# Router logits from the transposed sum, a rewritten slot chain, and bias products moved ahead of the experts

**Profiler page.** One profiled execution on the slowest core, in us unless ns is written; L12 is line 12 of the kernel. 1 busy time (PEld: TensorE's weight loads), 2 busy tenths in 40 slices (PEclk: granted clock), 3 DMA queues, 4 the chain that ended last, 5 costly groups with the idle time before them and its releaser, 6 DMA issues.

```text
span 442.0 us, 7572 instructions
## 1 busy us (share of the span) xinstructions
PE 393.4 (89%) x2048; PEld 272.0 (62%) x2048; DVE 238.3 (54%) x1110; ACT 131.4 (30%) x338; POOL 125.3 (28%) x134
## 2 busy tenths in 40 slices
PE   3999999999999999999999745999999999999500
PEld 1444544545445445454687633999999999989500
DVE  5763264373562663633867865454554554776622
ACT  1011201312012112011122220556656656645300
POOL 2000000006742060150334313000000057777773
PEclk9999999999999999999999956899999999999955
DMA  8999999999999797898811993499999999999832
GB/s 312 404 386 426 429 426 427 425 429 425 424 406 312 277 317 293 285 325 282 292 52 59 377 391 102 140 297 303 286 291 300 295 386 391 401 395 400 282 96 60
DMA packets 51501, 139.31 MB, mean 315 GB/s; under 512 B 6929, under 2 KB 15634, under 8 KB 42258
## 3 DMA queue, kind: packets, MB, share of 16 engines
q1 hardware_dynamic: 38162, 113.82, 69.4%
q10 hardware_dynamic: 9216, 16.78, 10.5%
q0 software_dynamic: 4096, 8.40, 5.4%
HBM read 115.90 MB, written 23.07 MB: 314 GB/s over the span
## 4 chain that ended last, share of the span: by engine, by line
PE 80%; DVE 7%; DMA 6%; POOL 3%; issue 2%; POOLq 0%; ACT 0%; SPq 0%; DVEq 0%
PE acc L688 37%; PE bank L806 13%; PE bank L816 12%; PE acc L696 7%; PE bank L799 3%; DMA adj_sb<-w_experts 3%; PE acc L771 3%; POOL adj_sb L318 2%; PE bank L717 2%; PE bank L705 2%; DMA adj_sb<-adj_t 1%; PE bank L711 1%; PE bank L725 1%; DMA expert_rows<-z_sb 1%; POOL dispatched_rows L308 1%
## 5 line engine op out<-in xcount | busy, mean ns | idle before, releaser
L688 PE MATMUL acc<-adj_sb,z_sb 128*128 128x512 f32 x384 | 169.7, 594 | 0.0
L308 POOL DMA_INDIRECT dispatched_rows<-rows_sb,slot_of x64 | 62.2, 972 | 206.2 <-DMA dispatched_rows<-zeros 98.6
L688 PEld LDWEIGHTS acc<-adj_sb,z_sb 128*128 128x128 f32 x384 | 71.1, 190 | 80.3 <-issue 80.3
L318 POOL DMA_INDIRECT adj_sb<-expert_rows,slot_of x64 | 60.8, 950 | 104.5 <-DMA expert_rows<-z_sb 87.1
L660 DVE COPY z_sb<-bank 128x128 f32<-128x128 f32 x128 | 37.2, 291 | 56.8 <-PE bank L816 56.8
L394 ACT ACTIVATE hid_t<-bank,adj_sb 128x128 f32<-128x128 f32 x120 | 37.5, 363 | 26.1 <-PE bank L806 26.1
L806 PE MATMUL bank<-xb_t,adj_sb 128*128 128x128 f32 x240 | 37.4, 278 | 1.3 <-DMA adj_sb<-w_experts 1.1
L638 DVE COPY xb_t<-bank 128x128 f32<-128x128 f32 x128 | 36.0, 282 | 4.3 <-PE bank L799 3.8
L816 PE MATMUL bank<-adj_sb,hid_t 128*128 128x128 f32 x240 | 36.9, 276 | 0.0
L799 PE MATMUL bank<-cst,xb 128*128 128x128 f32 x128 | 35.2, 277 | 1.0 <-DMA xb<-dispatched_rows 1.0
L394 ACT ACTIVATE hid_t<-bank,wb 128x128 f32<-128x128 f32 x88 | 27.5, 364 | 28.0 <-PE bank L806 27.8
(11 more groups left out here) (123 smaller groups left out, 444.0 us busy)
## 6 DMA issues: line engine op xcount, KB each, us to landing
adj_sb<-adj_t SPq DMA_DIRECT2D x56, 1024.0 KB, 12.2
adj_sb<-w_experts SPq DMA_DIRECT2D x60, 257.0 KB, 5.9
wb<-w_experts SPq DMA_DIRECT2D x44, 257.0 KB, 3.8
dispatched_rows<-zeros SPq DMA_DIRECT2D x8, 1024.0 KB, 20.9
adj_sb<-adj_tail SPq DMA_DIRECT2D x8, 1024.0 KB, 4.7
xb<-dispatched_rows ACTq DMA_DIRECT2D x32, 256.0 KB
expert_rows<-z_sb ACTq DMA_DIRECT2D x32, 256.0 KB, 4.7
zeros<-w_experts SPq DMA_DIRECT2D x12, 257.0 KB, 7.1
```

The source lines that it names most:

```text
L308: pool.indirect_dma_start(out=rows_dram[:, :], out_offset=bass.IndirectOffsetOnAxis(ap=slot_of[:, k, t:t + 1], axis=0), in_=rows_sb[:, t, ...
L318: pool.indirect_dma_start(out=pairs_sb[:, k, t, :], out_offset=None, in_=y_dram[0:written * QUAD * P, :], in_offset=bass.IndirectOffsetOnA ...
L688: last = pe.matmul(bank_acc[:, :], z_sb[:, c, :], adj_sb[:, s, i, :], start=(c == 0), stop=(c == TILES - 1))
```

**Timings so far.**

| what | value |
|---|---|
| time, median of 3 runs | 446.05 us (443.77 to 447.12) |
| the profiled execution: its time, its span | 443.82 us, 442.0 us |
| TensorE busy | 393.4 us, 89% |
| VectorE busy | 238.3 us, 54% |
| ScalarE busy | 131.4 us, 30% |
| Pool busy | 125.3 us, 28% |
| chain that ended last: PE, VectorE, DMA, Pool | 80%, 7%, 6%, 3% |
| mean granted TensorE clock | 0.951 |

**Task.**

```python
x = x + adj @ (layernorm(x) @ W.T + b)                   # x: 4096 x 128, adj: 4096 x 4096
xf = layernorm(x)                                        # no scale, no shift, eps 1e-5
logits = xf @ Wr + br                                    # 64 experts
topk_logits, topk_idx = top_k(logits, 2)
gates = softmax(topk_logits, axis=1)
combine[token, topk_idx] = gates                         # 4096 x 64, zero elsewhere
for e in range(64):
    y = relu(xf @ W1[e] + b1[e]) @ W2[e] + b2[e]         # hidden size 256
    out = out + combine[:, e:e+1] * y
x = x + out
```

**Patch.** Logits: the sum x1 is transposed instead of the normalised rows, and multiplied with the router weights less their column means; VectorE then multiplies by the reciprocal deviation as it adds the bias. The normalised rows are made after the two experts are chosen. Slots: the chain from ranks to slots is rewritten with running values kept per expert, and gates and their weighting come behind the slots. Bias products: all 32 tiles, in four groups of eight, run between the last pieces of routing and the first block; none is left in the expert turns. Pages: the first page that is given out is number three, so the first load and store hold one block and the last one holds the remainder; the gather of tile t waits for one block less than before, rounded up to whole stores. The diff, cut:

```diff
+FIRST = QUAD - 1
...
-DONE_AT = [E + K * (t + 1) for t in range(TILES)]
-assert DONE_AT[-1] == BLOCKS
-
-
-BIAS_AT = (1, 4, 5, 9, 11)
+PAIRS = OUTS // 2
+
+
+DONE_AT = [E - 1 + K * (t + 1) for t in range(TILES)]
+assert DONE_AT[-1] == BLOCKS - 1 and (FIRST + DONE_AT[0]) % QUAD == 0
+
+
+BIAS_AT = (1, 2, 3, 4)
...
+        bias_banks = ((acc[1], bank[5]), (bank[0], bank[1]), (bank[2], bank[3]), (acc[1], acc[0]))
...
-                written = -(-DONE_AT[t] // QUAD)
+                written = -(-(FIRST + DONE_AT[t]) // QUAD)
...
+                act.wait_ge(x1t_done, j + 1)
+                act.copy(x1_t[:, 0:tiles * P], x1t_ps[:, 0:tiles * P]).then_inc(x1t_copied, 1)
                 act.wait_ge(var_ready, j + 1)
                 act.activation(sd[:, 0:tiles], mv[:, 0:tiles, 1], ACT.Sqrt, bias=eps[:, 0:1]).then_inc(sd_ready, 1)
-                act.wait_ge(xlnt_done, j + 1)
-                act.copy(xln_t[:, 0:tiles * P], xlnt_ps[:, 0:tiles * P]).then_inc(xlnt_copied, 1)
-                act.copy(rows_sb[:, bass.ds(first, tiles), :], xln[:, 0:tiles, :]).then_inc(rows_copied, 1)
+                act.copy(x_sb[:, bass.ds(first, tiles), :], x1[:, 0:tiles, :]).then_inc(x1_kept, 1)
+                if isinstance(j, int) and j == CHUNKS - 1:
+                    copy_combine(0)
                 act.wait_ge(gap_ready, j + 1)
                 act.activation(ex[:, 0:tiles], gap[:, 0:tiles], ACT.Exp).then_inc(ex_ready, 1)
+                if not (isinstance(j, int) and j == CHUNKS - 1):
+                    act.activation(early_root[:, :], eps[:, :], ACT.Sqrt)
...
+                dve.tensor_scalar_add(centre[:, :], ident, -1.0 / D).then_inc(centre_ready, 1)
...
+            dve.tensor_copy(wc[:, :], logit_ps[:, 0:E]).then_inc(wc_ready, 1)
...
-                rstep(dve.tensor_tensor(x1, agg_ps[:, 0:tiles * D].rearrange("p (q d) -> p q d", d=D), x1, ALU.add))
+                rstep(dve.tensor_tensor(x1[:, qs, :], agg_ps[:, 0:tiles * D].rearrange("p (q d) -> p q d", d=D),
+                                        x_sb[:, bass.ds(first, tiles), :], ALU.add))
...
                 for q in range(tiles):
-                    last = dve.bn_stats(stats[:, q, :], x_sb[:, bass.ds(first + q, 1), :])
+                    last = dve.bn_stats(stats[:, q, :], x1[:, q, :])
                 rstep(last)
                 after()
                 carry_wait()
...
                 dve.wait_ge(sd_ready, j + 1)
                 rstep(dve.reciprocal(rstd[:, qs], sd[:, qs]))
                 after()
+                dve.wait_ge(logits_done, j + 1)
                 for q in range(tiles):
-                    last = dve.tensor_scalar(xln[:, q:q + 1, :], x_sb[:, bass.ds(first + q, 1), :], mv[:, q, 0:1],
-                                             rstd[:, q:q + 1], ALU.subtract, ALU.mult)
-                last.then_inc(xln_ready, 1)
-                dve.wait_ge(logits_done, j + 1)
-                rstep(dve.tensor_tensor(logits[:, qs, :], logit_ps[:, 0:tiles * E].rearrange("p (q e) -> p q e", e=E),
-                                        bc(br_bc, tiles), ALU.add))
+                    last = dve.scalar_tensor_tensor(logits[:, q, :], logit_ps[:, q * E:(q + 1) * E], rstd[:, q:q + 1], br_bc[:, :],
+                                                    ALU.mult, ALU.add)
+                rstep(last)
...
+                rstep(dve.tensor_tensor(onehot[:, kq, :], bc(iota_e, K * tiles), by_tile(top_f[:, kq], K * tiles), ALU.is_equal))
+                after()
+                dve.tensor_tensor(chosen[:, qs, :], onehot[:, 0:tiles, :], onehot[:, tiles:K * tiles, :], ALU.add).then_inc(chosen_ready, 1)
+                for q in range(tiles):
+                    last = dve.tensor_scalar(rows_sb[:, bass.ds(first + q, 1), :], x1[:, q:q + 1, :], mv[:, q, 0:1], rstd[:, q:q + 1],
+                                             ALU.subtract, ALU.mult)
+                last.then_inc(rows_ready, 1)
+
+
+                dve.wait_ge(rank_done, j + 1)
+                ranks = rank_ps[:, 0:tiles * E].rearrange("p (q e) -> p q e", e=E)
+                total = rank_ps[:, tiles * E:(tiles + 1) * E]
+                counted = rstep(dve.tensor_tensor(upto_n[:, :], total, upto[:, :], ALU.add))
+                rstep(dve.tensor_tensor(over_d[:, :], total, over[:, :], ALU.add))
+                rstep(dve.tensor_tensor(moved_d[:, :], total, moved[:, :], ALU.add))
+                after(counted)
+                modded = rstep(dve.tensor_scalar(over_n[:, :], upto_n[:, :], P - 1, None, ALU.bitwise_and))
+                rstep(dve.tensor_tensor(past[:, qs, :], ranks, bc(left, tiles), ALU.is_ge))
+                placed = rstep(dve.tensor_tensor(slot_c[:, qs, :], ranks, bc(base, tiles), ALU.add))
+                after(modded)
+                rstep(dve.tensor_tensor(added[:, :], over_d[:, :], over_n[:, :], ALU.subtract))
+                rstep(dve.tensor_tensor(moved_n[:, :], moved_d[:, :], over_n[:, :], ALU.subtract))
+                after(placed)
+                rstep(dve.tensor_tensor(k_tiles(onehot_p, tiles), k_tiles(onehot, tiles), by_k(past[:, qs, :], tiles), ALU.mult))
+                after(placed + 1)
+                summed = rstep(dve.tensor_tensor_scan(ends[:, :], added[:, :], zero_e[:, :], given[:, 0:1], ALU.add, ALU.add))
+                weighed = rstep(dve.tensor_tensor(k_tiles(slot_w, tiles), k_tiles(onehot, tiles), by_k(slot_c[:, qs, :], tiles), ALU.mult))
+                after(summed)
+                shifted = rstep(dve.tensor_tensor(shift_d[:, :], ends[:, :], moved_n[:, :], ALU.subtract))
+                after(weighed)
+                rstep(dve.reduce_sum(slot_a[:, kq], slot_w[:, kq, :], axis=AX.X))
+                after(shifted)
+                rstep(dve.tensor_tensor(slot_d[:, kq, :], onehot_p[:, kq, :], bc(shift_d, K * tiles), ALU.mult))
+                after()
+                rstep(dve.reduce_sum(slot_b[:, kq], slot_d[:, kq, :], axis=AX.X))
+                after()
+                rstep(dve.tensor_tensor(slot_i[:, kq], slot_a[:, kq], slot_b[:, kq], ALU.add))
+                after()
+                dve.tensor_scalar(slot_p[:, kq], slot_i[:, kq], P - 1, 2, ALU.bitwise_and, ALU.logical_shift_left)
+                rstep(dve.tensor_scalar(slot_u[:, kq], slot_i[:, kq], 7, QUAD - 1, ALU.logical_shift_right, ALU.bitwise_and))
+                rstep(dve.tensor_scalar(slot_i[:, kq], slot_i[:, kq], (1 << 15) - QUAD * P, None, ALU.bitwise_and))
+                after()
+                rstep(dve.tensor_tensor(slot_p[:, kq], slot_p[:, kq], slot_u[:, kq], ALU.bitwise_or))
+                after()
+                dve.tensor_tensor(slot_of[:, :, bass.ds(first, tiles)], slot_p[:, kq].rearrange("p (k q) -> p k q", k=K),
+                                  slot_i[:, kq].rearrange("p (k q) -> p k q", k=K), ALU.bitwise_or).then_inc(slots_ready, 1)
+
+
+                rstep(dve.tensor_scalar(le[:, :], ends[:, :], block_start, 0.0, ALU.is_le, ALU.add, accum_out=le_n[:, :]))
+                after()
+                rstep(dve.scalar_tensor_tensor(le_m[:, :], le_n[:, :], float(E), le_n[:, :], ALU.is_lt, ALU.mult))
+                after()
+                rstep(dve.tensor_tensor(expert_of[:, :], expert_of[:, :], le_m[:, :], ALU.add))
+                assert done[0] == EXPERTS_STEP, done[0]
...
+                if last_piece:
+                    return
...
+            for c in range(4):
+                for half in range(2):
+                    add_bias(c, half)
...
-                pe.wait_ge(xln_ready, j + 1)
+                pe.wait_ge(r_step, R_STEPS * j + 1)
...
+            def turn_combine(p):
+
+                pe.wait_ge(combine_ready, 2 * (p + 1) + (p == PAIRS - 1))
+                if p >= 1:
+                    pe.wait_ge(combt_copied, p)
                 for h in range(TPC):
                     t = 2 * (p * TPC + h)
                     last = pe.transpose(combt_ps[:, h * P:(h + 1) * P], combine[:, t:t + 2, :].rearrange("p q e -> p (q e)"), ident)
                 last.then_inc(combt_done, 1)
+
+            def bias_pair(p):
+
                 pe.wait_ge(combt_copied, p + 1)
-                if p >= 1:
-                    pe.wait_ge(bias_added, 4 * p)
+                if p == PAIRS - 1:
+                    pe.wait_ge(bias_added, 4)
                 for h in range(TPC):
-                    last = bias_product(bias_banks[h // 2], h % 2, h)
+                    at = h % 2
+                    last = pe.matmul(bias_banks[p][h // 2][:, 2 * at * D:2 * (at + 1) * D], combine_t[:, p, h * P:(h + 1) * P],
+                                     b2_sb[:, :, :].rearrange("p h d -> p (h d)"), start=True, stop=True)
                 last.then_inc(bias_done, 1)
...
-                pe.wait_ge(r_step, R_STEPS * chunks)
+                pe.wait_ge(r_step, R_STEPS * (chunks - 1) + EXPERTS_STEP)
...
-            EXPERTS_AT = 9
+            EXPERTS_AT = 1
...
+            pe.matmul(logit_ps[:, 0:E], centre[:, :], wr[:, :], start=True, stop=True).then_inc(wc_done, 1)
```

(201 more changed lines are left out.)

85 lines of the change are left out of this document (26 added, 59 removed).

**Predicted.** The prediction took Pool's back-to-back gathers to bound the kernel's end, so only their earlier start counts. Its terms, 1.2 + 1.5 + 2.2 + 1.5 - 0.7 = 5.7 us earlier, gave 440.3 us, range 436.0 to 445.0.

**Effect.** Run time went down by 0.83%.

The changed kernel takes 441.13 us, the kernel before 445.1 us (medians of 14 runs each); the ratio is 0.9917, interval 0.9898 to 0.9937. So it is 4.0 us faster, 0.8%.

A forecast was written before the change was run, and what follows sets the result against it.

The forecast's parts named there:

- within 1%: Whole kernel: the measured time lies within 1% of the kernel before; chance 0.28.
- faster by over 1%: Whole kernel: the change makes it faster by more than 1%; chance 0.66.
- Pool's gathers set the end: Kernel's end: Pool issues 64 gathers 1.25 us apart, so only an earlier start of the first ones counts.
- Last piece of routing: End of routing: transposes need only the sum, 2.0 us off; about 0.8 taken back; net 1.2 us.
- What the piece before takes back: Last piece of routing: work left over by the piece before takes back about 0.8 of the 2.0 us.
- the way to a slower kernel: Last rank counts stand behind four bias products; slots over 2 us later, expert stage held up by 3; 449 us; slower 0.06.
- The slot chain: Last piece of routing: trades dependent steps for wider operations, counted as even.
- Experts at full clock from the start: Start of expert stage: moved products keep TensorE awake, so first blocks run at full clock; about 1.5 us off.
- Bias products out of the turns: Expert turns: each loses about 1.1 us, two turns lie ahead of the first gathers; 2.2 us off.
- Pages numbered from three: First gathers: first goes at 65 blocks instead of 68, second tile needs 69; about 1.5 us of three blocks remain.
- Centring the router weights once: Centring the weights holds TensorE once, costing about 0.7 us.

**Why the time fell by 4 us and not by more.**

Two marks are used below. Times are counted from the start of the second adjacency chunk, because the end of the first one, with its loads, lay between 35.74 and 38.19 us in the six traces. Block 64 (the 65th) opens the third turn of the experts; the gathers of the first two token tiles wait for 65 to 69 blocks.

The main cause, shown: the kernel ends 6.4 to 6.5 us after Pool has started the last of its 64 gathers, 1.25 us apart, and the run of gathers starts sooner after the first expert block because the bias products (gates times b2) left the expert turns. With those products, their transposes, copies and sums left out of the kernel before, and all else as it was, the time fell from 445.0 to 442.51 us, ratio 0.9937 (0.9913 to 0.9961), and the first gather came 2.99 us sooner after the experts' first transposes; that is 2.5 of the 4.0 us. The page numbering adds about 1 us in the traces: with pages numbered from 0 in the changed kernel the run of gathers started 9.44 us after the second layer of block 64, and 8.42 us in the changed kernel itself. In time this is not shown; the median rose by 0.9 us, but the ratio to the kernel before was the same (0.9918 and 0.9917). The routing, most of the change's text, moved nothing: from the second adjacency chunk to the experts' first transposes it takes 239.60 us before and 239.50 after.

The prediction was 440.3 us, 5.7 us less, with a range of 436.0 to 445.0; the measured 441.13 us lies in it. The fall of 0.8% is the case "within 1%", which had been given 0.28; "faster by over 1%" had 0.66. Point by point:

- That Pool's gathers set the end, so that only what comes ahead of the first ones counts: right. From the start of the gap-free run of gathers to the end of the span it is 85.53 us before, 86.00 after, 85.59 with pages from 0 and 85.38 without the turns' products.
- Last piece of routing, forecast at 1.2 us: 0.1 us. This is the step that failed. Transposing the sum instead of the normalised rows was to bring the logits 2.0 us sooner, and brought 2.22. What the piece before takes back was put at 0.8 and measured 0.80, in part by luck: 0.45 of it went away when a standstill of TensorE was moved (below). The rank counts were left out of the sum: they stand in TensorE's order behind a group of four bias products and the four transposes of the next, and VectorE waited 1.82 us for them. The forecast had this as the way to a slower kernel and gave the sum no share of it. With the rank counts moved ahead of those products the wait was gone and the experts started 1.88 us sooner after the second chunk; that kernel took 439.87 us, ratio to the kernel before 0.9875 (0.9840 to 0.9910). How much of that kernel's 1.3 us over the changed one is real in time, the runs don't settle.
- The slot chain (VectorE's steps from the ranks to the slots), forecast as even: 0.45 us shorter for a piece of two tiles (4.64 to 4.19 us), and 0.1 us longer for one of four (229.97 to 235.77 before, 233.22 to 239.13 after). The rows of the changed kernel by operation and form suggest why; no run changed the chain alone:

```profile
L583 DVE TENSOR_TENSOR shift_d<-ends,moved_n 128x64 f32<-128x64 f32 x4 | 0.9, 216 | 0.0
...
L578 DVE TENSOR_TENSOR onehot_p<-onehot,past 128x256 f32<-128x256 f32 x2 | 0.8, 416 | 0.0
...
L578 DVE TENSOR_TENSOR onehot_p<-onehot,past 128x512 f32<-128x512 f32 x2 | 1.4, 682 | 0.0
```

  The last figures of a row are the mean ns of one and the idle us before. From 256 to 512 columns an operation grows by 266 ns, 1.04 ns a column, which leaves some 150 ns in each that do not depend on the width. The chain has 21 instructions before and after; what it has fewer of are steps that wait for the one ahead. Before, the operation behind shift_d needs its result and starts 0.26 us after it (263.39 to 263.65); after, the one behind it does not and starts 0.14 us after it (267.17 to 267.31), so a part of the fixed time is hidden. Against that, each operation that grows from 256 to 512 columns costs 266 ns more. The Trainium skill (VectorE: DVE Perf Modes, the section on the TRN2 errata) states such a fixed cost for each instruction, measured there as about 150 cycles of 0.96 GHz; as an estimate from that page it is 156 ns, and this trace agrees with its 150 ns.
- Experts at full clock from the start, forecast at 1.5 us because the moved products keep TensorE awake: nothing. The products did bring the granted clock to 1.00 (2.4 GHz) from 266 us on, but they ended at 275.56, TensorE then stood still for 3.06 us before the first transposes, and from 280 to 282 us the granted clock was 0.50 (1.2 GHz): the first layer of the first block took 1.15 us, against 1.20 before. Where the rank counts came first, the standstill was 1.00 us, the granted clock stayed at 1.00 and the same layer took 0.68 us, and block 64 came 1.0 us sooner after the first transposes. The Trainium skill (TensorE: Matmul & The Clock Gate, part 1) says that half clock is the default and activity releases it; both traces agree, with 0.50 behind the 3.06 us and 1.00 behind the 1.00 us. So both failed terms go back to one order of calls: counted from the second chunk the products end at about the same time either way (236.4 and 236.6 us), and late rank counts make the rows land later behind them (239.5 instead of 237.6 us).
- Bias products out of the turns, forecast at 2.2 us: with the products left out of the kernel before, 2.07 us at the second layer of block 64, and 2.99 us at the first gather, because the third turn's transposes of the gates also stood ahead of the store (0.2 us) and the store landed after 5.0 instead of 5.7 us; the latter may be chance.
- Pages numbered from three (the first gather goes at 65 blocks instead of 68, but the second tile's needs 69), forecast at 1.5 us of three blocks: 1.0 us. The reason held: the second tile's gather waited 2.01 us. Up to the issue of the store that the run of gathers waits for, it is 1.4 us, close to the forecast; the rest is that store's landing, 5.42 instead of 5.00 us. Such stores landed after 4.0 to 6.3 us in these traces, so this part may be chance.
- Centring the router weights once, forecast to cost 0.7 us: 0.93 us.

TensorE's standstill for the early experts' numbers (1.4 us) was another suspect. With them turned four tiles later the last sum came only 0.45 us sooner; TensorE stood still 0.79 us before another sum instead and still waited 1.76 us for the last one, which VectorE starts at once behind its work for the piece before.

Added up from the traces, the terms after the second chunk's start are -0.1 us for the routing, -4.25 from the first transposes to the run of gathers (81.13 to 76.88) and +0.47 behind it; with 0.93 for centring they give -2.95 us. The measured ratio's interval allows 2.8 to 4.5 us less, so the sum fits at its edge; the last microsecond between it and the medians is not explained. That the measured 4.0 us came nearer to the forecast 5.7 us than the traced 2.95 us is luck as far as the runs tell: one term gave 0.1 instead of 1.2 us and another nothing instead of 1.5.

**What to carry to other kernels.**

Work that fills an engine's idle time must stand behind the short operations of the chain it is meant to hide, in that engine's own order: four bias products and four transposes ahead of the rank counts cost 1.7 of the 2.2 us that the shorter path to the logits had won, and the experts' full clock with it. When a queue of equal steps ends the kernel, count from the first step after which it runs without a gap, not from its first step: here three blocks of head start, about 1 us each, moved the run by 1.0 us. And a chain rewritten into fewer waiting steps of wider operations should be sized by the fixed and the per-column time of the rows, once for each width that occurs: it won 0.45 us at two tiles and lost 0.1 us at four.

**What the runs showed that was not expected.**

At the last piece of routing TensorE worked on bias products from 260.15 us on, nearly without a pause, and still ran them at half clock (granted clock 0.50 from 260 to 264 us; 2.08 us for four instructions against 1.03 in an expert turn before) until the rank counts at 264.58; the next eight took 1.99 us, full clock. The end of the first adjacency chunk, which the change does not touch, lay between 35.74 and 38.19 us in six traces, so a difference of 2 us between two spans can arise in the first 40 us.
